# Another order of the vector, scalar and pool calls and of the loads over the first 25 blocks of a two-layer graph kernel

## The chip, the cores and the metric

The kernel runs on one core of one Trainium2 chip. The metric is the time of one execution on the device in microseconds (us); of several runs the median counts. Engines are named as the profile names them: PE (matrix multiply), DVE (vector), ACT (scalar), POOL (GpSimd) and SP, which here only issues the loads and stores.

## The reference, cut to what matters

Two graph layers act on `x` (4096 rows of 256) with a dense weighted adjacency matrix `adj` (4096 by 4096, float32).

```python
def _L0_gnn_ref(x, adj, W, b):
    deg = adj.sum(axis=1)
    dis = (deg + EPS) ** (-0.5)
    a_norm = dis[:, None] * adj * dis[None, :]
    return (a_norm @ x) @ W.T + b

h = jnp.maximum(_layernorm(x, axis=-1), 0.0)
x = x + _L0_gnn_ref(h, adj, L0_gnn_W, L0_gnn_b)
h = jnp.maximum(_layernorm(x, axis=-1), 0.0)
x = x + _L1_gnn_ref(h, adj, adj, L1_gnn_ptr, ...)   # attention: q @ k.T inside a graph, adj as bias,
                                                     # -1e6 outside the graph, softmax, @ values
```

The first layer needs all of `adj` twice: by rows, for the degrees `deg` and for the row minima and exponentials that the second layer's softmax wants for entries outside a row's own graph, and transposed, as the operand of the product `a_norm @ h`.

## The kernel before

The change touches the first half of the kernel, the **sweeps**. The node rows are 32 tiles of 128. A row number r stands for tile `r // 2 + 16 * (r % 2)`. There are 64 blocks w of the transposed matrix, each 128 rows by 2048 columns (1.05 MB); a row tile of `adj` is 2.10 MB, a group of four tiles of `x` 0.52 MB. To keep float32 accuracy, every operand is split into a high part, rounded to the multiplier's format, and a low part, the rest. Sweep v multiplies block v with the features of one row tile, in 24 matmuls of 512 columns (high by high, low by high, high by low; lines 421 to 423 in `mm3`), into the eight banks `ps0` to `ps7`. Sweeps 0, 2 use the features of row 0, sweeps 1, 3 those of row 1, sweeps 4, 6 row 2, sweeps 5, 7 row 3; from there groups of four rows: sweeps 8 to 11 and again 12 to 15 use rows 4 to 7, sweeps 16 to 23 rows 8 to 11. At the end of sweeps 1, 3, 5, 7, 11, 15, 19 and 23 the eight banks hold a partial sum that DVE adds to `aggT`; the next sweep starts in the first bank and waits for it.

Each engine has its own program, written out by hand; it does its calls strictly in that order, and semaphores alone tie the engines together. The calls that the change moves are:

- **SP**: `load_raw(w)` (block w into a ring of 6; from w = 6 it waits for the end of sweep w - 6), `load_row(r)` (row tile r; even rows share two buffers and wait for the exponentials of row r - 4, odd rows share one and wait for the sum of row r - 2), `load_x(m)`, `load_biases()`. All go through one queue in the order of issue.
- **ACT**: `split(w)` for even w (copies block w to its high part `ahi`, a ring of 4, so from w = 4 it waits for the end of sweep w - 4), `rowsum(r)` (degree of row r, line 825), `exp_row(r)` (line 832, needs the row's minimum), `scaled(r)` (two instructions: features `gf` and their high part `Ghi`, lines 847 and 852).
- **POOL**: `split(w)` for odd w (line 696), `feature_scales(m)` (three small instructions), `degree(r)` (four small instructions after `rowsum(r)`, five for rows 0 and 1, which also wait for DVE's `upper_sum(r)`), `scaled(r)` (low part `Glo` of the features, line 688).
- **DVE**: `split(w)` for every w (low part `alo`, line 1075), `gather(v, j0, j1)` (banks j0 to j1 into `aggT`, lines 1160 and 1162), `least_first(r)` and `least_second(r)` (the row's minimum over its two halves, lines 1128 to 1138), `moments(m)` (layer norm, lines 1084 and 1087), `upper_sum(r)`.

A sweep v can begin when block v's low part is there, when `Glo` of its row is there (first use) and when the bank has been gathered (first sweep into the banks):

```python
if sc == 0:
    pe.wait_ge(g_lo, r + 1)
...
elif h == 0:
    wait_lo(pe, v)
...
if first:
    bank_free(qi, j)
```

After the sweeps come the projection, the attention inside the graphs and the off-graph share, which the change leaves as they are.

Of the kernel before, what the change touches and what calls it, by code (L numbers as in the profile page):

```python
# [87 lines left out]
def gnn_kernel(nc, x, adj, adjT, W0T, b0, ptr, Wq, bq, Wk, bk, WvT, bv, out):  # L88


    with ExitStack() as ctx:
# [345 lines left out]
        def _(sp):  # L437
# [66 lines left out]
            load_raw(0); load_row(1); load_raw(1); load_raw(2); load_row(2); load_raw(3); load_row(3); load_x(1)  # L504
            load_raw(4)
            load_raw(5); load_raw(6); load_row(4); load_raw(7); load_row(5); load_raw(8); load_raw(9)
            load_row(6)
            load_biases(); load_raw(10); load_raw(11); load_row(7); load_x(2); load_raw(12); load_raw(13)
            load_row(8); load_raw(14); load_row(9)
            load_raw(15); load_row(10); load_raw(16); load_raw(17); load_row(11); load_raw(18); load_raw(19)  # L510
            load_x(3)
# [128 lines left out]
        def _(pool):  # L640
# [124 lines left out]
            feature_scales(0); degree(0); scaled(0); degree(1)  # L765
            split(1); scaled(1)
            split(3); degree(2); scaled(2); degree(3); scaled(3)
            split(5); feature_scales(1)
            split(7); degree(4); scaled(4); degree(5)
            split(9); scaled(5); degree(6)  # L770
            split(11); scaled(6); degree(7)
            split(13); scaled(7); feature_scales(2); degree(8); scaled(8)
            split(15); degree(9); scaled(9)
            split(17); degree(10); degree(11); scaled(10)
            split(19); scaled(11)
            split(21); feature_scales(3); degree(12); degree(13)
            split(23); scaled(12); scaled(13)
            split(25); degree(14); scaled(14); degree(15)
# [37 lines left out]
        def _(act):  # L816
# [73 lines left out]
            split(0, FIRST); split(0, SECOND); scaled(0); rowsum(1); scaled(1)  # L890
            split(2); exp_row(0); rowsum(2); scaled(2); rowsum(3)
            split(4); scaled(3)
            split(6); exp_row(2); rowsum(4); rowsum(5); scaled(4)
            split(8); scaled(5); rowsum(6)
            split(10); scaled(6); exp_row(4); rowsum(7)
            split(12); scaled(7); exp_row(6); rowsum(8)
            split(14); scaled(8); rowsum(9); scaled(9); exp_row(8)
            split(16); rowsum(10); rowsum(11); scaled(10)
            split(18); scaled(11)
            split(20); exp_row(10); rowsum(12); rowsum(13)  # L900
            split(22); scaled(12); scaled(13)
            split(24); exp_row(12); rowsum(14); scaled(14); rowsum(15)
            split(26); scaled(15)
# [163 lines left out]
        def _(dve):  # L1067
# [171 lines left out]
            split(0, FIRST, 1); upper_sum(1); split(0, SECOND, 2); least_first(0); least_second(0)  # L1239
            split(1)  # L1240
            split(2); gather(1, 0, 8)
            split(3); least_first(2); gather(3, 0, 3)
            split(4); gather(3, 3, 8); least_second(2); moments(1)
            split(5)
            split(6); gather(5, 0, 8)
            split(7); least_first(4); gather(7, 0, 3); least_second(4); gather(7, 3, 8)
            split(8)
            split(9); least_first(6)
            split(10)
            split(11); least_second(6)  # L1250
            split(12); moments(2)
            split(13); gather(11, 0, 8)
            split(14); least_first(8); least_second(8)
            split(15)
            split(16); gather(15, 0, 2); least_first(10); gather(15, 2, 8)
            split(17); least_second(10)
# [625 lines left out]
```

## Time and profile before

| | us |
|---|---|
| median of 3 runs | 712.09 (711.35 to 713.7) |
| the profiled execution, its own time | 711.44 |
| its span, first to last instruction | 709.6 |
| busy in the span: PE, DVE, ACT, POOL | 672.7, 585.2, 437.6, 276.8 |
| mean granted TensorE clock | 0.987 of full speed |

The span is the part of the profiled execution in which instructions ran; 1.8 us lie around it. The busy shares are means over stages with different limits: the sweeps fill the span up to about 395 us, the rest is attention. The change concerns about the first 185 us.

### The profile page before, as it was taken

Reading aid. Unit: us, or ns where it says so; the run is one execution under the profiler, and the core shown is the slowest. Engines: PE = TensorE matmul, PEld = TensorE weight load, DVE = VectorE, ACT = ScalarE, POOL = GpSimd, SP = SyncE. Lnnn points to the kernel's source line nnn. Section 1 sums busy time; section 2 is a strip of 40 time slices with the busy share of each in tenths; the row PEclk is TensorE's granted clock in tenths of the full one; section 3 lists DMA queues with packets and bytes.
Section 4 is the critical chain, followed back from the end, with each engine's and each line's share of the span. In section 5 each row is a group of like instructions: output and inputs, shape, how many; then the busy total and the mean of one; then the engine's idle time right before and its main releaser. Section 6 shows DMA issues by size and latency. Waiting matters only on the chain.

```text
span 709.6 us, 10088 instructions
## 1 busy us (share of the span) xinstructions
PE 672.7 (95%) x3733; PEld 579.2 (82%) x3733; DVE 585.2 (82%) x977; ACT 437.6 (62%) x492; POOL 276.8 (39%) x382
## 2 busy tenths in 40 slices
PE   1798699999999999999999999989999999999997
PEld 0577588788888888888888999988988988988987
DVE  4999997999999999899997678867677676676674
ACT  4768787867796877968620466646455545445543
POOL 5548463666557446475350565560000000000000
PEclk9999899999999999999999999999999999999999
DMA  8999999999999999999741122343465555565520
GB/s 320 425 421 413 411 416 385 364 406 349 416 417 411 391 420 373 410 426 379 244 147 35 41 75 91 110 157 105 178 218 183 193 183 171 181 208 160 175 82 18
DMA packets 43150, 186.48 MB, mean 263 GB/s; under 512 B 3895, under 2 KB 23512, under 8 KB 27608
## 3 DMA queue, kind: packets, MB, share of 16 engines
q1 hardware_dynamic: 43096, 185.78, 68.4%
q8 instruction: 31, 0.51, 0.3%
q14 instruction: 23, 0.19, 0.1%
HBM read 179.47 MB, written 6.29 MB: 262 GB/s over the span
## 4 chain that ended last, share of the span: by engine, by line
PE 80%; DVE 11%; DMA 4%; issue 2%; ACT 1%; POOL 1%; SPq 0%; DVEq 0%; POOLq 0%; ACTq 0%
PE ps L421 25%; PE ps L422 24%; PE ps L423 24%; PE ps L1789 4%; DVE alo L1075 3%; DMA row<-in_adj_dram 2%; DMA raw<-in_adjT_dram 2%; DVE aggT L1160 1%; DVE mn L1131 1%; DVE aggT L1162 1%; DVE mnb L1136 1%; DVE Wlo L1178 1%; PE ps L1660 1%; PE ps L1698 1%; ACT row L825 1%
## 5 line engine op out<-in xcount | busy, mean ns | idle before, releaser
L421 PE MATMUL ps<-ahi,Ghi 128*128 128x512 f32 x512 | 203.2, 397 | 26.4 <-POOL Glo L688 15.0
L422 PE MATMUL ps<-alo,Ghi 128*128 128x512 f32 x512 | 202.0, 395 | 0.0
L423 PE MATMUL ps<-ahi,Glo 128*128 128x512 f32 x512 | 201.7, 394 | 0.0
L1075 DVE TENSOR_TENSOR alo<-raw,ahi 128x2048 fp32r<-128x2048 f32 (+1 forms) x65 | 162.2, 2524 | 5.5 <-ACT ahi L840 3.5
L421 PEld LDWEIGHTS ps<-ahi,Ghi 128*128 128x128 f32 x512 | 97.9, 191 | 49.3 <-POOL Glo L688 15.1
L825 ACT ACTIVATE row<-row 128x4096 f32<-128x4096 f32 (+1 forms) x32 | 112.3, 3512 | 8.2 <-DMA row<-in_adj_dram 8.2
L423 PEld LDWEIGHTS ps<-ahi,Glo 128*128 128x128 f32 x512 | 97.8, 191 | 20.9
L422 PEld LDWEIGHTS ps<-alo,Ghi 128*128 128x128 f32 x512 | 97.9, 191 | 20.0
L696 POOL CAST ahi<-raw 128x2048 fp32r<-128x2048 f32 x32 | 69.9, 2185 | 54.2 <-PE ps L423 47.8
L840 ACT ACTIVATE ahi<-raw 128x2048 fp32r<-128x2048 f32 (+1 forms) x33 | 61.2, 1858 | 31.8 <-PE ps L423 28.5
L832 ACT ACTIVATE row<-row,nboff 128x4096 f32<-128x4096 f32 (+1 forms) x17 | 61.6, 3623 | 26.1 <-DVE nboff L1138 23.1
L421 PE MATMUL ps<-Vh,PTh 128*128 128x256 f32 x256 | 74.7, 292 | 0.3 <-DVE PTl L1446 0.2
L1027 ACT ACTIVATE PTh<-ps 128x512 fp32r<-128x512 f32 x64 | 38.0, 594 | 57.4 <-PE ps L1789 57.4
L1162 DVE TENSOR_TENSOR aggT<-aggT,ps 128x512 f32<-128x512 f32 x112 | 70.5, 681 | 2.0 <-PE ps L423 2.0
L423 PE MATMUL ps<-Vh,PTl 128*128 128x256 f32 x256 | 71.3, 279 | 0.0
L422 PE MATMUL ps<-Vl,PTh 128*128 128x256 f32 x256 | 71.3, 278 | 0.0
L701 POOL TENSOR_TENSOR dd<-nm,nmr 128x1 f32<-128x1 f32 (+1 forms) x20 | 3.9, 194 | 172.0 <-DVE nm L1319 172.0
L1446 DVE TENSOR_TENSOR PTl<-ps,PTh 128x512 fp32r<-128x512 f32 x64 | 44.2, 690 | 30.1 <-ACT PTh L1027 30.1
L421 PE MATMUL ps<-KTh,QTh 128*128 128x512 f32 (+1 forms) x160 | 61.5, 384 | 0.0
L423 PE MATMUL ps<-KTh,QTl 128*128 128x512 f32 (+1 forms) x160 | 59.1, 369 | 0.0
L422 PE MATMUL ps<-KTl,QTh 128*128 128x512 f32 (+1 forms) x160 | 59.0, 369 | 0.0
L1337 DVE CUSTOM_DVE_ANT_0 SE<-ps,adjr 128x512 f32<-128x512 f32 x64 | 43.8, 686 | 14.7 <-PE ps L423 13.7
(165 smaller groups left out, 1309.2 us busy)
## 6 DMA issues: line engine op xcount, KB each, us to landing
row<-in_adj_dram SPq DMA_DIRECT2D x30, 2048.0 KB, 11.7
raw<-in_adjT_dram SPq DMA_DIRECT2D x56, 1024.0 KB, 8.9
adjr<-in_adj_dram SPq DMA_DIRECT2D x16, 1024.0 KB, 5.6
offr<-in_adj_dram SPq DMA_DIRECT2D x15, 1024.0 KB, 5.1
raw<-in_adjT_dram SPq DMA_DIRECT2D x16, 512.0 KB, 7.2
xg<-in_x_dram SPq DMA_DIRECT2D x16, 256.0 KB, 7.6
row<-in_adj_dram SPq DMA_DIRECT2D x4, 1024.0 KB, 11.6
xa<-in_x_dram SPq DMA_DIRECT2D x4, 512.0 KB, 4.0
```

What stands on the lines that cost most here:

```text
L421: e.matmul(o, lh, rh, start=first, stop=False)
L422: e.matmul(o, lh, rl, start=False, stop=False)
L423: return e.matmul(o, ll, rh, start=False, stop=last)
L696: pool.tensor_copy(ahi[w % RING_A][:, :], raw[w % RAWS][:, :]).then_inc(hi_pool, 1)
L825: act.activation(part, part, ACT.Copy, accum_out=deg[:, col(t)]).then_inc(rowsum_done, 1)
L832: act.activation(part, part, ACT.Exp, bias=nboff[:, col(t)], scale=-OFF, accum_out=zz[:, 1, col(t)])\
L840: act.activation(ahi[w % RING_A][:, part], raw[w % RAWS][:, part], ACT.Copy).then_inc(hi_act, 1)
L1027: act.activation(PTh[q % 2][:, :], ps[4 + q % 2][:, :], ACT.Copy).then_inc(pt_hi, 1)
L1075: dve.tensor_tensor(alo[w % RAWS][:, part], raw[w % RAWS][:, part], ahi[w % RING_A][:, part].bitcast(F32), ALU.subtract).then_inc(lo_dve, 1)
L1162: dve.tensor_tensor(dst, dst, ps[j][:, :], ALU.add).then_inc(acc_done, 1)
L1337: dve.tensor_tensor_reduce(out=SE[p % 2][:, cols], in0=ps[jc][:, :], in1=adjr[p % 2][:, cols], scale=2.0, scalar=-3e38, op0=ALU.add, op1=A ...
L1446: dve.tensor_tensor(PTl[q % 2][:, :], ps[4 + q % 2][:, :], PTh[q % 2][:, :].bitcast(F32), ALU.subtract)\
```

## The change

The calls are the same ones with the same arguments, but for gathers that were cut in pieces and no longer are; the order in which four engines and the load queue take them differs up to block 25. From there on the programs are identical. The matrix engine's program is untouched. Since the loads take one line less, all later lines move up by one.

```diff
             load_x(0); load_row(0)
-            load_raw(0); load_row(1); load_raw(1); load_raw(2); load_row(2); load_raw(3); load_row(3); load_x(1)
-            load_raw(4)
-            load_raw(5); load_raw(6); load_row(4); load_raw(7); load_row(5); load_raw(8); load_raw(9)
-            load_row(6)
-            load_biases(); load_raw(10); load_raw(11); load_row(7); load_x(2); load_raw(12); load_raw(13)
-            load_row(8); load_raw(14); load_row(9)
-            load_raw(15); load_row(10); load_raw(16); load_raw(17); load_row(11); load_raw(18); load_raw(19)
-            load_x(3)
+            load_raw(0); load_row(1); load_raw(1); load_raw(2); load_raw(3); load_row(2); load_raw(4)
+            load_raw(5); load_row(3); load_x(1); load_raw(6); load_raw(7); load_row(4); load_row(5); load_raw(8)
+            load_row(6); load_raw(9)
+            load_raw(10); load_raw(11); load_x(2); load_row(7); load_raw(12); load_raw(13); load_raw(14)
+            load_row(8); load_row(9)
+            load_raw(15); load_raw(16); load_row(10); load_biases(); load_row(11); load_raw(17); load_x(3)
+            load_raw(18); load_raw(19)
...
-            feature_scales(0); degree(0); scaled(0); degree(1)
+            feature_scales(0); degree(0); degree(1); scaled(0)
             split(1); scaled(1)
-            split(3); degree(2); scaled(2); degree(3); scaled(3)
-            split(5); feature_scales(1)
-            split(7); degree(4); scaled(4); degree(5)
-            split(9); scaled(5); degree(6)
-            split(11); scaled(6); degree(7)
-            split(13); scaled(7); feature_scales(2); degree(8); scaled(8)
+            split(3)
+            split(5); degree(2); degree(3); scaled(2); scaled(3)
+            split(7); feature_scales(1); degree(4); degree(5); degree(6); scaled(4)
+            split(9)
+            split(11); scaled(5); scaled(6); degree(7); feature_scales(2); scaled(7)
+            split(13)
...
-            split(0, FIRST); split(0, SECOND); scaled(0); rowsum(1); scaled(1)
-            split(2); exp_row(0); rowsum(2); scaled(2); rowsum(3)
-            split(4); scaled(3)
-            split(6); exp_row(2); rowsum(4); rowsum(5); scaled(4)
-            split(8); scaled(5); rowsum(6)
+            split(0, FIRST); scaled(0); split(0, SECOND); rowsum(1); scaled(1)
+            split(2); exp_row(0); rowsum(2)
+            split(4); rowsum(3); scaled(2)
+            split(6); scaled(3); exp_row(2); rowsum(4); rowsum(5)
+            split(8); scaled(4); rowsum(6)
...
-            split(0, FIRST, 1); upper_sum(1); split(0, SECOND, 2); least_first(0); least_second(0)
+            split(0, FIRST, 1); split(0, SECOND, 2); upper_sum(1); least_first(0); least_second(0)
             split(1)
-            split(2); gather(1, 0, 8)
-            split(3); least_first(2); gather(3, 0, 3)
-            split(4); gather(3, 3, 8); least_second(2); moments(1)
+            split(2)
+            split(3); gather(1, 0, 8); least_first(2)
+            split(4); least_second(2); moments(1); gather(3, 0, 8)
             split(5)
-            split(6); gather(5, 0, 8)
-            split(7); least_first(4); gather(7, 0, 3); least_second(4); gather(7, 3, 8)
-            split(8)
-            split(9); least_first(6)
+            split(6)
+            split(7); gather(5, 0, 8); least_first(4)
+            split(8); least_second(4); gather(7, 0, 8)
+            split(9); moments(2)
             split(10)
-            split(11); least_second(6)
-            split(12); moments(2)
+            split(11); least_first(6); least_second(6)
+            split(12)
             split(13); gather(11, 0, 8)
-            split(14); least_first(8); least_second(8)
-            split(15)
-            split(16); gather(15, 0, 2); least_first(10); gather(15, 2, 8)
-            split(17); least_second(10)
-            split(18); moments(3)
+            split(14); least_first(8)
+            split(15); least_second(8)
+            split(16); least_first(10); gather(15, 0, 8)
+            split(17); moments(3)
+            split(18); least_second(10)
```

On POOL, before the first sweep, the program of before reads from `degree(0)` on (names end in the number of their buffer):

```order
L669 TENSOR_TENSOR deg<-deg,degb 128x1
L672 TENSOR_TENSOR deg<-deg,epsdeg 128x1
L674 TENSOR_TENSOR dis<-deg,mhalf 128x1
L679 TENSOR_TENSOR gs_133<-hs_87,dis 128x1
L682 TENSOR_TENSOR gs_133<-gs_133,hs_87 128x1
L688 TENSOR_TENSOR Glo<-gf_135,Ghi 128x256
L669 TENSOR_TENSOR deg<-deg,degb 128x1
```

and the changed one:

```order
L681 TENSOR_TENSOR gs_133<-gs_133,hs_87 128x1
L668 TENSOR_TENSOR deg<-deg,degb 128x1
L671 TENSOR_TENSOR deg<-deg,epsdeg 128x1
L673 TENSOR_TENSOR dis<-deg,mhalf 128x1
L678 TENSOR_TENSOR gs_134<-hs_87,dis 128x1
L681 TENSOR_TENSOR gs_134<-gs_134,hs_87 128x1
L687 TENSOR_TENSOR Glo<-gf_135,Ghi 128x256
```

The first `Glo`, which the first matmul of sweep 0 waits for, now stands behind the five instructions of `degree(1)`.

On DVE, around the low part of block 8 (`alo_105`; `alo_104` is that of block 7, `alo_106` of block 9), before:

```order
L1162 TENSOR_TENSOR aggT<-aggT,ps 128x512 x8
L1075 TENSOR_TENSOR alo_104<-raw_98,ahi_112 128x2048
L1128 SCALAR_TENSOR_TENSOR row_128<-penn,row_128 128x128
L1131 TENSOR_REDUCE mn<-row_128 128x1
L1162 TENSOR_TENSOR aggT<-aggT,ps 128x512 x3
L1136 TENSOR_REDUCE mnb<-row_128 128x1
L1138 TENSOR_SCALAR nboff<-mn,mnb 128x1
L1162 TENSOR_TENSOR aggT<-aggT,ps 128x512 x5
L1075 TENSOR_TENSOR alo_105<-raw_99,ahi_109 128x2048
L1075 TENSOR_TENSOR alo_106<-raw_100,ahi_110 128x2048
```

and now, from the first half of row 4's minimum on:

```order
L1127 SCALAR_TENSOR_TENSOR row_128<-penn,row_128 128x128
L1130 TENSOR_REDUCE mn<-row_128 128x1
L1074 TENSOR_TENSOR alo_105<-raw_99,ahi_109 128x2048
L1135 TENSOR_REDUCE mnb<-row_128 128x1
L1137 TENSOR_SCALAR nboff<-mn,mnb 128x1
L1161 TENSOR_TENSOR aggT<-aggT,ps 128x512 x8
L1074 TENSOR_TENSOR alo_106<-raw_100,ahi_110 128x2048
```

The low part of block 8 has moved ahead of the second half of the minimum and of all eight gathers of sweep 7; the gathers of sweep 5 stand behind the low part of block 7 now.

## Rows read from the trace of the kernel before

**Rows 1.** What PE waited for up to 330 us: total, times, longest.
```profile
PE ps L421 <- POOL Glo L688: 15.0, 1, 15.0
PE ps L421 <- issue: 5.5, 1, 5.5
PE ps L421 <- DVE alo L1075: 5.3, 3, 3.4
```
**Rows 2.** PE in time order: start, duration, matmul, idle before and its releaser.
```profile
21.66 0.79 PE L421 MATMUL ps<-ahi,Ghi 128*128 128x512 f32 x1 [15.02 <-POOL Glo L688]
...
25.64 0.39 PE L421 MATMUL ps<-ahi,Ghi 128*128 128x512 f32 x1
...
30.00 0.47 PE L421 MATMUL ps<-ahi,Ghi 128*128 128x512 f32 x1 [0.79 <-DVE alo L1075]
...
55.45 0.47 PE L421 MATMUL ps<-ahi,Ghi 128*128 128x512 f32 x1 [3.43 <-DVE alo L1075]
...
79.17 0.77 PE L421 MATMUL ps<-ahi,Ghi 128*128 128x512 f32 x1 [5.49 <-issue]
...
131.58 0.47 PE L421 MATMUL ps<-ahi,Ghi 128*128 128x512 f32 x1 [1.08 <-DVE alo L1075]
```
**Rows 3.** Stretches: length, busy PE, PEld, DVE, ACT, POOL, clock, DMA share, GB/s.
```profile
0.00:40.00 40.00, 19.84 (x89) 15.22 (x90) 29.24 (x54) 23.77 (x23) 21.42 (x34) 1.00 0.94 376
20.00:120.00 100.00, 88.63 (x363) 71.91 (x364) 93.97 (x95) 75.23 (x55) 55.53 (x62) 0.95 1.01 417
130.00:330.00 200.00, 198.90 (x876) 163.93 (x875) 196.39 (x190) 155.19 (x112) 119.12 (x126) 1.00 0.99 402
```
**Rows 4.** SP's block loads, each issued at a sweep's end, in time order.
```profile
119.65 0.34 SPq L473 DMA_DIRECT2D raw<-in_adjT_dram  x1
125.09 0.34 SPq L473 DMA_DIRECT2D raw<-in_adjT_dram  x1
```
**Rows 5.** ACT in time order: features of row 0, a row sum, block 4.
```profile
18.85 0.60 ACT L847 ACTIVATE gf<-xg,gs 128x256 f32<-128x256 f32 x1 [2.04 <-POOL gs L682]
19.48 0.42 ACT L852 ACTIVATE Ghi<-gf 128x256 fp32r<-128x256 f32 x1
...
31.40 3.62 ACT L825 ACTIVATE row<-row 128x4096 f32<-128x4096 f32 x1
...
41.46 1.92 ACT L840 ACTIVATE ahi<-raw 128x2048 fp32r<-128x2048 f32 x1 [0.22 <-DMA raw<-in_adjT_dram]
```
**Rows 6.** POOL in time order: degree of row 1 (first, last), features' low part, a cast.
```profile
21.87 0.87 POOL L669 TENSOR_TENSOR deg<-deg,degb 128x1 f32<-128x1 f32 x1 [0.26 <-ACT row L825]
...
23.98 0.19 POOL L682 TENSOR_TENSOR gs<-gs,hs 128x1 f32<-128x1 f32 x1
...
25.97 0.75 POOL L688 TENSOR_TENSOR Glo<-gf,Ghi 128x256 fp32r<-128x256 f32 x1
...
171.83 3.99 POOL L696 CAST ahi<-raw 128x2048 fp32r<-128x2048 f32 x1
```
**Rows 7.** DVE in time order.
```profile
19.80 1.23 DVE L1095 CUSTOM_DVE_ANT_0 rowjunk<-row 128x1024 f32<-128x1024 f32 x1 [1.30 <-DMA row<-in_adj_dram]
...
25.13 2.27 DVE L1136 TENSOR_REDUCE mnb<-row 128x1 f32<-128x2048 f32 x1
...
27.57 4.48 DVE L1075 TENSOR_TENSOR alo<-raw,ahi 128x2048 fp32r<-128x2048 f32 x2
31.97 4.87 DVE L1160 COPY aggT<-ps 128x512 f32<-128x512 f32 x8
...
51.46 1.40 DVE L1084 BATCH_NORM_STATS2 bnst<-xg 128x6 f32<-128x256 f32 x4
...
76.36 4.91 DVE L1075 TENSOR_TENSOR alo<-raw,ahi 128x2048 fp32r<-128x2048 f32 x2
...
171.78 6.19 DVE L1075 TENSOR_TENSOR alo<-raw,ahi 128x2048 fp32r<-128x2048 f32 x2
```
**Rows 8.** DVE's splits from 20 to 330 us as one group: busy, mean ns.
```profile
L1075 DVE TENSOR_TENSOR alo<-raw,ahi 128x2048 fp32r<-128x2048 f32 x54 | 136.1, 2550 | 5.5 <-ACT ahi L840 3.5 <-POOL ahi L696 2.0
```

More of the change, by code:

```diff
@@ L763, in chunks @@
                         split_agg(c + 3)
-            feature_scales(0); degree(0); scaled(0); degree(1)
+            feature_scales(0); degree(0); degree(1); scaled(0)
             split(1); scaled(1)
-            split(3); degree(2); scaled(2); degree(3); scaled(3)
-            split(5); feature_scales(1)
-            split(7); degree(4); scaled(4); degree(5)
-            split(9); scaled(5); degree(6)
-            split(11); scaled(6); degree(7)
-            split(13); scaled(7); feature_scales(2); degree(8); scaled(8)
[L773 to L778, printed above, removed]
+            split(3)
[4 more added lines that the diff above has]
+            split(13)
+            split(15); degree(8); degree(9); scaled(8)
+            split(17); scaled(9); degree(10); degree(11); scaled(10); scaled(11)
+            split(19)
+            split(21); feature_scales(3); degree(12)
+            split(23); degree(13); degree(14); scaled(12)
+            split(25); scaled(13); scaled(14); degree(15)
             split(27); scaled(15)
@@ L889, in _ @@
             rowsum(0); graph_rows()
-            split(0, FIRST); split(0, SECOND); scaled(0); rowsum(1); scaled(1)
-            split(2); exp_row(0); rowsum(2); scaled(2); rowsum(3)
-            split(4); scaled(3)
-            split(6); exp_row(2); rowsum(4); rowsum(5); scaled(4)
-            split(8); scaled(5); rowsum(6)
[L895 to L903, printed above, removed]
+            split(0, FIRST); scaled(0); split(0, SECOND); rowsum(1); scaled(1)
[3 more added lines that the diff above has]
+            split(8); scaled(4); rowsum(6)
+            split(10); scaled(5); exp_row(4); scaled(6); rowsum(7)
+            split(12); scaled(7); exp_row(6)
+            split(14); rowsum(8); rowsum(9)
+            split(16); scaled(8); scaled(9); rowsum(10); exp_row(8); rowsum(11)
+            split(18); scaled(10); scaled(11)
+            split(20); rowsum(12); exp_row(10); scaled(12)
+            split(22); rowsum(13)
+            split(24); scaled(13); rowsum(14); scaled(14); rowsum(15)
+            split(26); exp_row(12); scaled(15)
             split(28); exp_row(15); exp_row(14); rowsum(16)
```

## The prediction

> **What bounds the kernel now.** I read first what PE waited for, because PE is busy nearly always: up to 330 us it had a wait of 15.0 us for the first `Glo`, one of 5.5 us put down to "issue", and three for low parts, 5.3 us together [rows 1]. Then PE in time order, to see where these lie [rows 2]. The first sweep starts at 21.66. In steady flow a block load, issued when a sweep ends, follows the one before by 5.44 us [rows 4]; I take 5.45 for a sweep. Sweep 0 took 7.4: nine matmuls in 3.98 us up to 25.64, about 0.44 each, then fifteen at 5.45/24 = 0.23. The slow pace is that of the lower of the two clock levels; PE had idled 15 us. So sweep 1 was due at 29.05 and came at 30.00 (0.95 late). Sweep 5 was due at 30.0 + 4 x 5.45 = 51.8 and came at 55.45, 3.65 late, and after it eight matmuls were slow again (8 x 0.21 = 1.65). Sweep 8 was due at 73.45 and came at 79.17: 5.7 late, and ten slow matmuls (2.1). Sweep 17 was due at 130.3 and came at 131.58: 1.25. Sum of these losses behind the first matmul: 0.95 + 3.65 + 1.65 + 5.7 + 2.1 + 1.25 = 15.3. Check: 21.66 + 7.4 + 16 x 5.45 + 15.3 = 131.6.
>
> Next the stretches [rows 3]. From 20 to 120 the DMA share is 1.01 and DVE is busy 93.97 of 100; PE 88.6. From 130 to 330 PE is busy 198.9 of 200. So what can be won is these 15.3 us and part of the 15.0 ahead of them, and what sets it is in what order the saturated DMA queue and the saturated DVE serve the sweeps. Nothing after 131.58 up to 330 waits in PE.
>
> **The rules of the sum.** *Landings*: 376 GB/s up to 40 us are 15.04 MB, and from there 0.417 MB per us [rows 3]. Block 4 of before is complete at 14.68 MB of the queue, which is 39.1 us; ACT got it at 41.46 [rows 5]. So a transfer lands 2.2 us behind its place in the queue. *Durations*: DVE split 2.2 (4.48 for two), eight gathers 4.87, `moments` 1.6 (1.40 and a small instruction), half a row minimum 2.27, so `least_first` 2.5 and `least_second` 2.45 with the small ones; `upper_sum` 1.2 [rows 7]. ACT split 1.9, row sum 3.6, features 0.60 + 0.42 [rows 5]. POOL: `degree(1)` 2.3 from 21.87 to 24.17, of which its first instruction lost 0.7, so 1.6 without; `Glo` 0.75 [rows 6].
>
> *POOL against DVE*: a cast that started beside a DVE split took 3.99, and the two splits of that time 6.19 instead of 4.48 [rows 6, 7]: one waits for the other. I charge DVE with a cast of 1.9 where one is pending. The Trainium skill ("SBUF — State Buffer", Who interferes with whom) has it that a DVE instruction with two SBUF inputs and a GpSimd instruction that reads SBUF exclude each other for a whole instruction, and that issue order decides who blocks. Row and rule agree that the split is such a case; by the rule no price follows before the issue order is known, and without any such charge the gain below would come out about 3 us larger.
>
> **The change, part by part.** *The first matmul.* `Glo` of row 0 now stands behind `degree(1)`, and on ACT the features of row 0 ahead of the second half of block 0. ACT: features 18.85 to 19.8, half a block to 20.85, row sum 1 to 22.8. DVE: half split 20.9 to 22.05, `upper_sum(1)` to 23.25. POOL: `degree(1)` 23.3 to 25.0, `Glo` to 25.75. First matmul 25.8 instead of 21.66: **4.15 lost**. Bounds: 3.5 (nothing blocks) and 5 (both POOL steps meet a DVE split).
>
> *DVE from there on*, never idle: row 0's minimum to 28.2; splits 1, 2, 3 with the cast of block 3 in between, 3 x 2.2 + 1.9, to 36.8; gather(1) to 41.65; `least_first(2)` 44.15; split 4 46.35; `least_second(2)` 48.8; moments 50.4; gather(3) 55.25; splits 5 to 7 with 0.55 for a POOL instruction 62.4; gather(5) 67.25; `least_first(4)` 69.75; split 8 71.95; `least_second(4)` 74.4; gather(7) 79.25; split 9 81.45; moments 83.05; splits 10, 11 87.45; row 6's minimum 92.4; splits 12, 13 with 0.65 for POOL 97.45; gather(11) 102.3; split 14, `least_first(8)`, split 15, `least_second(8)`, split 16 113.85; a wait for row sum 10 to 115.0; `least_first(10)` 117.5; gather(15) 122.35; split 17 124.55. Before, split 9 ended at 81.27 (two splits of 4.91 from 76.36, and one end overlaps) [rows 7]: DVE itself is no faster up to there. What changes is what it does before it.
>
> *PE by these*: sweep 0 25.8; 1 33.2; 2 38.65; 3 44.1; sweep 4 due 49.55 but the first bank is gathered at 51.05 (wait 1.6); sweep 5 due 56.6, low part 57.5 (0.95); 6 63.15 (0.15, bank); 7 68.6; sweep 8 due 74.05, bank at 75.05 (1.05; its low part has been there since 72); sweep 9 due 80.55, low part 81.5 (1.0); 10 87.0; 12 98.15 (0.25, bank); 17 at 125.4. **Waits: 5.0 in place of 15.3.** The longest is 1.6; between 1.08 us of idle, after which there was no slow stretch, and 3.43, after which there was [rows 2], it is nearest the former, so no slow clock is charged. The other end is 1.65 for sweep 4 and 1.65 for one later, of which sweeps 8 and 9 hide up to 2.
>
> *Landings under the new order* (row 3 at 15.20 MB, row 6 at 25.17, block 8 at 23.07, block 9 at 26.21, block 17 at 45.78). Row 3 lands 42.6, later than before; ACT's sum of it ends at 46.2, the features of row 2 follow and `Glo` for sweep 4 is there at 48.6, before 49.55. Row 6 lands 66.5, its sum ends at 70.1, and `Glo` of row 4, which now stands behind `degree(6)`, comes at 74.3, before the bank at 75.05. Block 9 lands at 69. Block 17 lands about 116 (45.78 MB, 0.417), its low part is needed at 125. All are in time; the queue holds 1 MB or more at every wait of SP that I worked through up to block 15, so it stays saturated.
>
> *The rest of the moved calls* (the biases' load, pieces of gathers joined, row sums ahead of features from row 8 on) lie beside PE's work: DVE's splits 18 to 25 end 2 to 4 us ahead of their sweeps. If that cover is gone, they cost what DVE is late.
>
> **Sum.** -10.3 by waits, +4.15 at the start: 6.15 earlier at sweep 17. DVE's splits average 2.55 [rows 8] against 2.24 without a neighbour, 0.31 x 17 = 5.3 us over this stretch; I have charged it with 3.1. Half or less of the missing 2.2 falls where PE waits for DVE: 0.65 off. **Net -5.5.** The profiled execution took 711.44, so 705.9; its own time is 0.65 below the median 712.09, so the median becomes **706.6**.
>
> From sweep 25 on all programs are as before, and the lead stays if the loads keep up: from 130 to 330 the queue moves 402 of 417 GB/s [rows 3], which is 200 x 15/417 = 7.2 us to spare, over 5.5.
>
> **Rivals.** *(a) More contention or slow clock* (chance 0.20): POOL's casts get in first, the whole 2.2 us and one or two slow stretches reach PE: gain 0.9 to 3.5, 708.5 to 711. For it: the order on POOL packs small instructions just where DVE does splits 5 to 7 and 14. Against it: the waits of sweeps 5, 8 and 9 swallow up to 3 us of PE's own delay. *(b) Given back later* (0.12): DMA at 0.99 and DVE at 196.4 of 200 from 130 to 330 [rows 3] cannot be 5.5 earlier; rows land as before, and DVE waits for row sums. Then 2 us or less stay: 710 to 712. Against it: the 7.2 us above, and DVE's 3.6 idle plus its own lead. *(c) Slower* (0.07): the features' low part becomes the bound. `Glo` of row 4 hangs on row 6: load after `exp_row(2)`, sum, `degree(6)`, `Glo`. It has 0.7 us to spare at sweep 8 and 1 more at sweep 9. From 1.7 us on, each us late is one lost; beyond 1.7 + 5.5 = 7.2 the kernel is slower, and at 10 it is 2.8 slower (714.9). It needs the load queue to run dry before row 6, and it holds 2.4 MB (5.7 us) when `exp_row(2)` ends by my count. *(d) Gain over 8* (0.06): no charge for POOL, a shorter start: 703.
>
> **Chances.** My forecast (gain 3.5 to 8, 704.1 to 708.6) has 0.55. Each of this kernel's measurements can tell about 0.3%, 2.1 us. Faster by more: 0.55 + 0.06 + 0.15 of (a) and a little of (b), 0.78. Within: 0.14, slower 0.08. The range 703.5 to 710.3 leaves out the far end of (d), the upper part of (a) and (b), and (c).
>
> **What would show it.** First matmul at 25.8 with a wait of some 19 us for `Glo`. Waits of PE up to sweep 17 of 1 to 2 us each, none of 3 or more, and only the first slow stretch. Sweep 9 at 81 to 83, sweep 17 at 125 to 127 instead of 131.58. DVE busy over 95 of 100 from 21 to 113. After that the same gap to before up to the end. Wrong would be: a wait of over 3 us for `Glo` or for a low part at sweeps 4 to 9 (my DVE ledger or the landing of rows 3 or 6 failed), or a lead that shrinks between 130 and 330 (rival b).

## The result and the profile after

| | before | changed |
|---|---|---|
| median | 711.72 us (710.34 to 713.7, 4 runs) | 702.96 us (701.09 to 703.86, 4 runs) |
| profiled execution / its span | 711.44 / 709.6 us | 703.17 / 701.4 us |

The ratio is 0.989, with a 95% interval of 0.986 to 0.992: faster by 1.1% (the quotient of the two medians is 0.988). The forecast had the direction and the mechanism; the time is 0.5 us under the lower end of its range. As ratios to the 712.09 us that it started from, the range is 0.988 to 0.997, and the result lies at its lower end.

First the busy times on the page of the changed kernel (busy us, share of the span, instructions):

```profile
span 701.4 us, 10089 instructions
PE 667.0 (95%) x3733; PEld 574.5 (82%) x3733; DVE 582.0 (83%) x977; ACT 437.2 (62%) x492; POOL 273.0 (39%) x382
```

PE's busy time fell by 5.7 us, as it has fewer slow matmuls, and its idle time by the rest. What it waits for, the same view as [rows 1] (the lines with the changed loads are one lower):

```profile
PE ps L421 <- POOL Glo L687: 19.7, 1, 19.7
PE ps L421 <- DVE aggT L1159: 1.6, 1, 1.6
PE ps L421 <- DVE alo L1074: 1.3, 2, 0.7
PE ps L421 <- DVE aggT L1161: 0.4, 1, 0.4
```

The wait for the first `Glo` is longer by 4.7 us; the 10.8 us of the other waits have become 3.3. PE in time order, beside [rows 2]; the seventh row is the last stall of the sweeps, and the row of before that answers to it stands in a fence of its own:

```profile
26.35 0.80 PE L421 MATMUL ps<-ahi,Ghi 128*128 128x512 f32 x1 [19.71 <-POOL Glo L687]
...
51.41 0.47 PE L421 MATMUL ps<-ahi,Ghi 128*128 128x512 f32 x1 [1.62 <-DVE aggT L1159]
...
57.80 0.47 PE L421 MATMUL ps<-ahi,Ghi 128*128 128x512 f32 x1 [0.66 <-DVE alo L1074]
...
74.75 0.47 PE L421 MATMUL ps<-ahi,Ghi 128*128 128x512 f32 x1 [0.37 <-DVE aggT L1161]
...
81.14 0.47 PE L421 MATMUL ps<-ahi,Ghi 128*128 128x512 f32 x1 [0.68 <-DVE alo L1074]
...
125.10 0.39 PE L421 MATMUL ps<-ahi,Ghi 128*128 128x512 f32 x1
...
363.91 0.80 PE L421 MATMUL ps<-ahi,Ghi 128*128 128x512 f32 x1 [0.62 <-DVE alo L1074]
```

```profile
370.46 0.80 PE L421 MATMUL ps<-ahi,Ghi 128*128 128x512 f32 x1 [0.62 <-DVE alo L1075]
```

Sweep 17 begins at 125.10 without any wait, against 131.58 before: 6.5 us ahead. At the last stall the lead is 370.46 - 363.91 = 6.55 us, so in this execution the sweeps give nothing of it back. The stretches, as in [rows 3]:

```profile
20.00:120.00 100.00, 90.23 (x386) 73.14 (x387) 98.13 (x104) 82.11 (x62) 55.35 (x68) 1.00 1.01 418
130.00:330.00 200.00, 199.98 (x882) 165.10 (x881) 195.78 (x182) 159.46 (x116) 114.30 (x129) 1.00 1.00 406
```

From 20 to 120 us DVE is busy 98.1 of 100 (94.0 before) and the queue is as full as it was. DVE has the same work to do; up to sweep 9 the gain comes from what it does first. Behind sweep 9 something else keeps the lead: in the kernel before DVE stood 3.5 us for block 16, the longest of its waits between 20 and 120 us, and in the changed kernel it shows no wait from 21.5 to 120 us. Of the kernel before:

```profile
118.14 2.29 DVE L1075 TENSOR_TENSOR alo<-raw,ahi 128x2048 fp32r<-128x2048 f32 x1 [3.49 <-ACT ahi L840]
```

From 130 to 330 us the queue moves 406 instead of 402 GB/s.

The profiled execution gained 711.44 - 703.17 = 8.27 us: 6.55 up to the last stall and 1.65 behind it (span less stall: 339.1 before, 337.5 after). There the programs are the same. One place of the attention shows most of it; the two rows begin at the same matmul of both kernels, first before, then after (columns as in [rows 3]):

```profile
464.40:470.00 5.60, 5.57 (x34) 5.57 (x35) 0.17 (x1) 1.10 (x2) 2.42 (x2) 0.70 0.47 174
```

```profile
457.60:463.00 5.40, 5.27 (x45) 5.27 (x46) 0.94 (x4) 1.76 (x4) 3.45 (x3) 1.00 0.50 185
```

Both come behind an idle of 2.2 us; before, the granted clock was 0.70 after it, now 1.00: 34 matmuls in 5.6 us, which at the pace of the second row would take 4.1. Over the fourteen profiled executions here, which have one and the same attention, the part from the last stall on takes 335.5 to 339.6 us. So these 1.65 us lie within the scatter, and no run ties them to the change.

### The profile page after: what moved, and what is told of

It is laid out like the page before. It is cut to its first block, busy times and chain, and to the rows that moved or that the text cites. A ratio compares the mean times of both kernels' runs of the same rounds, so it can differ in the third digit from the quotient of the medians.

```text
span 701.4 us, 10089 instructions
## 1 busy us (share of the span) xinstructions
PE 667.0 (95%) x3733; PEld 574.5 (82%) x3733; DVE 582.0 (83%) x977; ACT 437.2 (62%) x492; POOL 273.0 (39%) x382
## 4 chain that ended last, share of the span: by engine, by line
PE 83%; DVE 12%; POOL 1%; DMA 1%; issue 1%; ACT 1%; SPq 0%; DVEq 0%; POOLq 0%; ACTq 0%
PE ps L421 26%; PE ps L422 25%; PE ps L423 25%; PE ps L1788 4%; DVE alo L1074 4%; DMA row<-in_adj_dram 1%; DVE aggT L1159 1%; DVE aggT L1161 1%; DVE mn L1130 1%; DVE mnb L1135 1%; DVE Wlo L1177 1%; PE ps L1659 1%; POOL deg L671 1%; PE ps L1697 1%; DVE rowjunk L1094 0%
## 5 line engine op out<-in xcount | busy, mean ns | idle before, releaser
L1074 DVE TENSOR_TENSOR alo<-raw,ahi 128x2048 fp32r<-128x2048 f32 (+1 forms) x65 | 159.9, 2491 | 5.1 <-ACT ahi L839 3.3
L695 POOL CAST ahi<-raw 128x2048 fp32r<-128x2048 f32 x32 | 70.9, 2219 | 52.2 <-PE ps L423 35.5
L831 ACT ACTIVATE row<-row,nboff 128x4096 f32<-128x4096 f32 (+1 forms) x17 | 61.6, 3622 | 18.1 <-DVE nboff L1137 16.7
## 6 DMA issues: line engine op xcount, KB each, us to landing
raw<-in_adjT_dram SPq DMA_DIRECT2D x56, 1024.0 KB, 10.2
```

The lines of the kernel that those rows point to most:

```text
L695: pool.tensor_copy(ahi[w % RING_A][:, :], raw[w % RAWS][:, :]).then_inc(hi_pool, 1)
L831: act.activation(part, part, ACT.Exp, bias=nboff[:, col(t)], scale=-OFF, accum_out=zz[:, 1, col(t)])\
L1074: dve.tensor_tensor(alo[w % RAWS][:, part], raw[w % RAWS][:, part], ahi[w % RING_A][:, part].bitcast(F32), ALU.subtract).then_inc(lo_dve, 1)
```

## The experiments

Theory A is the prediction's: DVE is saturated up to sweep 9, and the change takes row minima and gathers out of the way of low parts that PE wants first. The rivals are named in the expectations.

**Whose order carries the gain.** Six kernels mix the two versions by whole programs; the programs that the change touches are those of DVE, ACT and POOL and the order of the loads. The edits are subsets of the diff that stands ahead; of each, a few lines.

DVE alone: all of DVE's changed order in the kernel before.

```diff
-            split(2); gather(1, 0, 8)
+            split(2)
...
-            split(7); least_first(4); gather(7, 0, 3); least_second(4); gather(7, 3, 8)
+            split(7); gather(5, 0, 8); least_first(4)
```

> The kernel before with the changed order of DVE alone. Theory A (DVE's ledger to block 9, then ACT's place for block 16): sweep 9 at 80 to 81; then the old ACT order still has exp_row(8) ahead of its copy of block 16, so DVE waits 3 us or more for it, as in the run of the two moves, and sweep 17 comes at 127 to 130; 1 to 4 us of gain, 706 to 709 where before is 710. Theory D (DVE's order is the whole of it): sweep 17 at 125 or earlier, 702 to 704.

Measured: 711.02 us, ratio 1.0004 (0.9993 to 1.0015). Sweep 9 begins at 82.06, 4.8 us earlier than in the kernel before (86.82), and all of it is lost at sweep 16. DVE and ACT of this kernel, in time order:

```profile
109.63 2.28 DVE L1136 TENSOR_REDUCE mnb<-row 128x1 f32<-128x2048 f32 x1
111.94 0.21 DVE L1138 TENSOR_SCALAR nboff<-mn,mnb 128x1 f32<-128x1 f32 x1
117.85 2.29 DVE L1075 TENSOR_TENSOR alo<-raw,ahi 128x2048 fp32r<-128x2048 f32 x1 [5.69 <-ACT ahi L840]
121.45 0.29 DVE L1128 SCALAR_TENSOR_TENSOR row<-penn,row 128x128 f32<-128x128 bf16 x1 [1.31 <-ACT row L825]
```

```profile
112.19 3.73 ACT L832 ACTIVATE row<-row,nboff 128x4096 f32<-128x4096 f32 x1 [1.08 <-DVE nboff L1138]
115.83 0.18 ACT L832 ACTIVATION_READ_ACCUMULATOR row<-row,nboff 128x1 f32 x1
115.91 1.90 ACT L840 ACTIVATE ahi<-raw 128x2048 fp32r<-128x2048 f32 x1
117.72 3.61 ACT L825 ACTIVATE row<-row 128x4096 f32<-128x4096 f32 x1
```

```profile
124.80 0.47 PE L421 MATMUL ps<-ahi,Ghi 128*128 128x512 f32 x1 [4.41 <-DVE aggT L1162]
```

ACT's old program has `exp_row(8)` ahead of `split(16)`. The exponentials wait for DVE's minimum at 111.94, then the split, then DVE: 5.7 us in which the saturated engine has nothing to do. Then it waits for the sum of row 10 too, the partial sum of sweep 15 is added late, and PE waits 4.4 us and runs slowly for seven matmuls.

The loads alone, and DVE's old order in the changed kernel:

```diff
-            load_raw(0); load_row(1); load_raw(1); load_raw(2); load_row(2); load_raw(3); load_row(3); load_x(1)
+            load_raw(0); load_row(1); load_raw(1); load_raw(2); load_raw(3); load_row(2); load_raw(4)
```

> The kernel before with the changed order of the loads alone. Theory A: no gain; ACT's sum of row 3, which stands ahead of its copy of block 4, waits for row 3 until about 42 instead of 37.5, so the low part of block 4 comes some 4 us later and PE waits there: 712 to 717. Theory B: 703 to 707.

```diff
-            split(7); gather(5, 0, 8); least_first(4)
+            split(7); least_first(4); gather(7, 0, 3); least_second(4); gather(7, 3, 8)
```

> The changed kernel with DVE's old order. Theory A: sweep 8 waits for its low part until about 79 to 81 again, the late start is hidden in the waits, 710 to 714. Theory B: loads, ACT and POOL keep the gain, 703 to 706.

Measured: 711.87 us, 1.0029 (1.0007 to 1.0051), for the loads alone; 713.99 us, 1.0041 (1.0023 to 1.0059), without DVE's part. Both have the old waits at sweeps 5 and 8, 3.5 and 5 to 5.7 us. The loads alone begin to lose earlier than expected: block 3 lands sooner, POOL's cast of it (at 27.50 instead of 32.18) falls beside DVE's low parts of blocks 1 and 2, which take 5.95 instead of 4.48 us, and PE waits 2.4 us at sweep 1 with slow matmuls behind it. Block 4's copy is 4.5 us later, as expected, but PE, late already, waits only 0.4 for it. Of the second kernel:

```profile
59.42 0.47 PE L421 MATMUL ps<-ahi,Ghi 128*128 128x512 f32 x1 [3.53 <-DVE alo L1074]
...
81.67 0.77 PE L421 MATMUL ps<-ahi,Ghi 128*128 128x512 f32 x1 [5.65 <-issue]
```

So within this change DVE's order is necessary, and by the run before it is not sufficient. The old loads in the changed kernel:

```diff
-            load_raw(5); load_row(3); load_x(1); load_raw(6); load_raw(7); load_row(4); load_row(5); load_raw(8)
+            load_raw(5); load_raw(6); load_row(4); load_raw(7); load_row(5); load_raw(8); load_raw(9)
```

> The changed kernel with the old order of the loads. Theory A: block 4 lands at 41.3 instead of 36, still before DVE takes it at 44.4; sweeps 4, 5, 8, 9 within 1 us of the changed kernel, total within 2 us of it. Theory B (the loads are needed): 3 us or more slower than it.

Measured: 705.58 us, 0.9927 (0.9906 to 0.9948). That is 3.5 us more than the changed kernel on the same chip (702.07, below), so theory B's number is met and A's is not. Sweep 9 comes at 82.37, 1.6 us later than in that run, and the last stall at 367.18, 2.6 later; 1.9 of it is there by sweep 17. The small waits from 214 to 257 us are not the loads' doing alone: the unaltered changed kernel has one of them too, 0.59 us at 234.45. The loads are worth some 3 us here, but only on top of the rest.

ACT's old order in the changed kernel, and DVE's and ACT's changed orders together in the kernel before:

```diff
-            split(2); exp_row(0); rowsum(2)
-            split(4); rowsum(3); scaled(2)
+            split(2); exp_row(0); rowsum(2); scaled(2); rowsum(3)
+            split(4); scaled(3)
```

> The changed kernel with ACT's old order; DVE, POOL and the loads as changed. Theory A (behind sweep 9 DVE can go on only if ACT gives it block 16 and the sum of row 10, which the old ACT order puts behind the exponentials of row 8): DVE idles 4 to 6 us for block 16 near 111 to 117 us and again for row sum 10; the partial sum of sweep 15 is added late, PE waits 3 to 5 us at sweep 16 and runs slowly for a few matmuls after it; 706.5 to 709.5. Theory B (ACT's order is not what matters, the lead hangs on DVE, POOL and the loads): sweep 17 stays near 125 and the time at 702 to 704.

Measured: 714.89 us, 1.0046 (1.0032 to 1.0061), worse than A said. The stall for block 16 is there (DVE idles 6.5 us, PE waits 5.05 at sweep 16, at 129.77), but A had missed an earlier one:

```profile
42.87 0.60 ACT L846 ACTIVATE gf<-xg,gs 128x256 f32<-128x256 f32 x1 [6.77 <-POOL gs L681]
...
47.43 1.90 ACT L839 ACTIVATE ahi<-raw 128x2048 fp32r<-128x2048 f32 x1
```

```profile
49.36 2.43 DVE L1074 TENSOR_TENSOR alo<-raw,ahi 128x2048 fp32r<-128x2048 f32 x1 [5.42 <-ACT ahi L839]
```

```profile
56.55 0.76 PE L421 MATMUL ps<-ahi,Ghi 128*128 128x512 f32 x1 [6.22 <-DVE aggT L1159]
```

ACT's old program makes the features of row 2 ahead of block 4's split, and they hang on POOL's `degree(2)`, which the changed POOL does only behind `split(5)`. ACT waits 6.8 us with block 4 behind it, DVE 5.4, PE 6.2.

```diff
-            split(14); scaled(8); rowsum(9); scaled(9); exp_row(8)
-            split(16); rowsum(10); rowsum(11); scaled(10)
+            split(14); rowsum(8); rowsum(9)
+            split(16); scaled(8); scaled(9); rowsum(10); exp_row(8); rowsum(11)
```

> The kernel before with the changed orders of DVE and ACT together; POOL and the loads as before. Theory A: the two programs are each other's condition, and POOL and the loads give little: the wait at sweep 16 is gone, sweep 17 begins at 125 to 127, 702.5 to 706. Theory B: the loads and POOL's order are needed too: rows or features come late against the new order, a wait of 3 us or more stands in PE between sweeps 4 and 17, 708 to 712.

Measured: 717.19 us, 1.0079 (1.0058 to 1.0101), slower than both theories. Here ACT's new program meets POOL's old one:

```profile
111.37 0.75 POOL L688 TENSOR_TENSOR Glo<-gf,Ghi 128x256 fp32r<-128x256 f32 x1 [5.66 <-ACT Ghi L852]
112.07 1.89 POOL L696 CAST ahi<-raw 128x2048 fp32r<-128x2048 f32 x1
```

```profile
113.99 2.29 DVE L1075 TENSOR_TENSOR alo<-raw,ahi 128x2048 fp32r<-128x2048 f32 x1 [6.98 <-POOL ahi L696]
```

POOL's old program has the low part of row 8's features ahead of `split(15)`; ACT now makes these features only behind `split(16)`. POOL waits, DVE stands for 7.0 us, and sweep 16 waits 4.1 us again. So my theory of one missing partner fell in this form: ACT's order and POOL's belong together too. POOL's order alone, in either kernel, was not run.

**Which calls.** Two moves on DVE alone, in the kernel before: the low part of block 5 ahead of a minimum, that of block 8 ahead of a gather and a minimum.

```diff
-            split(4); gather(3, 3, 8); least_second(2); moments(1)
-            split(5)
+            split(4); gather(3, 3, 8)
+            split(5); least_second(2); moments(1)
...
-            split(7); least_first(4); gather(7, 0, 3); least_second(4); gather(7, 3, 8)
-            split(8)
+            split(7); least_first(4)
+            split(8); gather(7, 0, 8); least_second(4)
```

> The kernel before with two moves on DVE alone: the low part of block 5 ahead of least_second(2) and moments(1), the low part of block 8 ahead of the gathers of sweep 7 and of least_second(4). Theory A (what counts is which DVE work stands ahead of the low parts that PE wants next; DVE's total up to the low part of block 9 is the same): first matmul at 21.7 as before, sweep 5 on time at about 52, sweep 8 at 70 to 71, sweep 9 at about 79.5 after a wait of 3 us for its low part, gain about 6 us, 703 to 708. Theory B (the order of the loads carries the gain, since the queue is saturated up to 118 us): at most 1 us, 710.5 to 712.5.

Measured: 707.37 us, 0.9933 (0.9909 to 0.9958); the profiled execution took 711.73, the longest of the six. The waits of 3.4 and 5.5 us at sweeps 5 and 8 are gone, the longest up to sweep 8 is now 1.0, and sweep 9 starts at 80.61, 6.2 us earlier than before. What comes next is late by this order: a wait of 3.8 us at sweep 9 with twelve slow matmuls behind it, and DVE waits 3.5 us for block 16 behind the same exponentials, so that sweep 17 waits 2.2. In this execution the lead at the last stall is only 0.2 us.

Then, on top of DVE's changed order (711.02 us), one exchange on ACT, and a second one:

```diff
-            split(14); scaled(8); rowsum(9); scaled(9); exp_row(8)
-            split(16); rowsum(10); rowsum(11); scaled(10)
+            split(14); scaled(8); rowsum(9); scaled(9)
+            split(16); exp_row(8); rowsum(10); rowsum(11); scaled(10)
```

> The kernel before with DVE's changed order, and on ACT one pair exchanged: the split of block 16 ahead of the exponentials of row 8, which still stand ahead of row sum 10. Theory A, worked out from the trace of the DVE-only run: ACT splits block 16 at 111 to 113 instead of 116 to 118, so DVE's first wait of 5.7 us nearly goes, but row sum 10 still ends only at about 120.4 instead of 121.3, and DVE waits for that instead; sweep 16 still waits 3 to 4 us; 709 to 711. Rival (block 16 alone is what is late): the wait at sweep 16 is under 1 us and the time is 705 to 707.5.

```diff
-            split(14); scaled(8); rowsum(9); scaled(9); exp_row(8)
-            split(16); rowsum(10); rowsum(11); scaled(10)
+            split(14); scaled(8); rowsum(9); scaled(9)
+            split(16); rowsum(10); exp_row(8); rowsum(11); scaled(10)
```

> As the run before, and the sum of row 10 ahead of the exponentials of row 8 as well: ACT takes block 16, row sum 10, exponentials of row 8, row sum 11; all else of ACT, POOL and the loads as before. Theory A: row sum 10 ends near 116.7, DVE adds the partial sum of sweep 15 from about 119, sweep 16 waits less than 1 us and there is no slow stretch there; a small wait of up to 1 us may stand at sweep 17; 705 to 707.5. Rival (the whole of ACT's order or the loads are needed): row loads slip behind the later exponentials and the time stays at 709 to 712.

Measured: 710.16 us, 0.998 (0.9967 to 0.9993), and 706.80 us, 0.9936 (0.9913 to 0.9958), both as theory A had it. DVE with one exchange, and with two:

```profile
113.94 2.97 DVE L1075 TENSOR_TENSOR alo<-raw,ahi 128x2048 fp32r<-128x2048 f32 x1 [0.81 <-ACT ahi L840]
121.24 0.29 DVE L1128 SCALAR_TENSOR_TENSOR row<-penn,row 128x128 f32<-128x128 bf16 x1 [4.33 <-ACT row L825]
```

```profile
113.41 2.96 DVE L1075 TENSOR_TENSOR alo<-raw,ahi 128x2048 fp32r<-128x2048 f32 x1 [0.80 <-ACT ahi L840]
117.01 0.29 DVE L1128 SCALAR_TENSOR_TENSOR row<-penn,row 128x128 f32<-128x128 bf16 x1 [0.64 <-ACT row L825]
```

With the first exchange block 16 is in time, and the wait moves to the next thing that ACT owes DVE, the sum of row 10: 4.3 us. With the second it is down to 0.64, sweep 16 does not wait, and sweep 17 waits 0.45. Two exchanged calls on ACT are what lets DVE's order give something.

**The start, and further in the same direction.** The changed kernel with the old order at the very start, so that the first `Glo` is not behind `degree(1)`:

```diff
-            feature_scales(0); degree(0); degree(1); scaled(0)
+            feature_scales(0); degree(0); scaled(0); degree(1)
...
-            split(0, FIRST); scaled(0); split(0, SECOND); rowsum(1); scaled(1)
+            split(0, FIRST); split(0, SECOND); scaled(0); rowsum(1); scaled(1)
...
-            split(0, FIRST, 1); split(0, SECOND, 2); upper_sum(1); least_first(0); least_second(0)
+            split(0, FIRST, 1); upper_sum(1); split(0, SECOND, 2); least_first(0); least_second(0)
```

> The changed kernel with the old order of the first calls on ACT, POOL and DVE, so that the first Glo no longer stands behind degree(1). First matmul at 21.7 instead of 26.35. Theory A (DVE's ledger sets sweeps 4, 5, 8 and 9): only what DVE starts earlier comes back, about 1 us, 701 to 703; the waits at sweeps 1 to 5 grow by some 3.5 us. Rival C (the late start is a loss of its own): all 4.7 us come back, 697.5 to 699.5.

Measured: 700.58 us, 0.9859 (0.9836 to 0.9882).

```profile
21.98 0.80 PE L421 MATMUL ps<-ahi,Ghi 128*128 128x512 f32 x1 [15.34 <-POOL Glo L687]
...
31.77 0.47 PE L421 MATMUL ps<-ahi,Ghi 128*128 128x512 f32 x1 [1.57 <-DVE alo L1074]
...
50.29 0.47 PE L421 MATMUL ps<-ahi,Ghi 128*128 128x512 f32 x1 [1.95 <-DVE aggT L1159]
...
80.01 0.47 PE L421 MATMUL ps<-ahi,Ghi 128*128 128x512 f32 x1 [0.58 <-DVE alo L1074]
```

The start is 4.4 us earlier; at sweep 9 1.1 of it is left and at the last stall (363.30) 0.6, no more than two executions of the changed kernel differ by there. PE waits for DVE at sweeps 1 and 4 instead, and runs slowly behind the second of these waits. The late start of the changed kernel is nearly free.

The changed kernel itself on another chip, to see how far such numbers repeat:

> The changed kernel once more, on one chip with the others. First matmul at 26 to 26.5, sweep 9 at 81, sweep 17 at 125, the end of the sweeps 6.5 us ahead of before. The rest of the gain in the first comparison, 1.65 us, came in the attention, which no one changed, where before had eight slow matmuls: if that is chance, the gain here lies between 6.5 and 8.5 us and the attention's stretch differs between runs of one and the same program.

Measured: 702.07 us, 0.9875 (0.9856 to 0.9894), waits of 0.8, 0.66, 0.38 and 0.7 us at sweeps 4, 5, 8 and 9. The kernel with the old start, 0.9859, cannot be told from it. In this execution the lead is 7.2 us at sweep 17 (124.38) and 5.9 at the last stall (364.60), so 1.3 are given back between them. The interval stands for a gain of 7.5 to 10.2 us, more than these sweeps show; the profiled execution, 704.65, is the longest of the four, and where the others gain more was not traced.

On top of the old start, gathers ahead of low parts and second halves of the minima later on DVE, and on POOL the low part of row 4's features ahead of `degree(6)`; of the edit:

```diff
-            split(3); gather(1, 0, 8); least_first(2)
-            split(4); least_second(2); moments(1); gather(3, 0, 8)
-            split(5)
+            split(3); least_first(2)
+            split(4); gather(3, 0, 8)
+            split(5); least_second(2); moments(1)
```

> The kernel with the old start, and on DVE the gathers of sweeps 1, 3, 5, 7 and 11 ahead of the split and of the second half-minima behind them, features' low part of row 4 ahead of degree(6) on POOL. Theory A: the same DVE work, but PE waits less for a bank: sweep 4 at 46, sweep 9 at 76 to 78, sweep 13 at 100; 2 to 3 us faster than the one with the old start alone, 697 to 699. Rival E (row minima come too late, the exponentials and with them the loads of rows 6 and 8 slip): the same as the one with the old start or slower, 700 to 704.

Measured: 709.17 us, 0.9972 (0.9955 to 0.999); nearly the whole gain is lost. What POOL and ACT waited for up to 330 us in this kernel:

```profile
POOL ahi L695 <- DMA raw<-in_adjT_dram: 25.0, 6, 8.9
```

```profile
ACT row L831 <- DVE nboff L1137: 29.2, 8, 7.3
```

In the kernel with the old start alone these are 21.0 and 13.0 us (16.7 and 16.7 in the changed kernel). A minimum that comes later makes the exponentials late. These hold the row's buffer, and the next row's load stops the queue of blocks behind it: SP's row loads wait 42.2 us for exponentials, 14.0 the longest, against 28.6 and 7.1 with the old start alone. They also stand ahead of row sums in ACT's program: the sum of row 6 ends 3 us later (74.0 instead of 70.9), and with it what POOL does behind `degree(6)`; PE waits 3.3 us for `Glo` of row 5 at 81.94. How the loss divides between the two was not separated. A minimum can be moved behind the low parts only as far as ACT and the load queue allow.

## Why the prediction was right, and where it was off

- **The mechanism held.** Sweep 9 was said for 81.55 and came at 81.14; the low part of block 9 was to end at 81.45 and did at 81.0. DVE of the changed kernel, beside [rows 7]:

```profile
69.28 2.28 DVE L1074 TENSOR_TENSOR alo<-raw,ahi 128x2048 fp32r<-128x2048 f32 x1
71.48 2.28 DVE L1135 TENSOR_REDUCE mnb<-row 128x1 f32<-128x2048 f32 x1
...
73.92 4.86 DVE L1161 TENSOR_TENSOR aggT<-aggT,ps 128x512 f32<-128x512 f32 x8
78.70 2.29 DVE L1074 TENSOR_TENSOR alo<-raw,ahi 128x2048 fp32r<-128x2048 f32 x1
```

  Block 8's low part (the first row) is ready 3 us before its sweep; before, it came behind the gather and the minimum. As said, DVE is no faster to block 9, only in another order.
- **The waits came nearly as sized.** The prediction counts how much later a sweep begins than 5.45 us behind the last one. For sweeps 4, 5, 6, 8, 9, 12 it has 1.6, 0.95, 0.15, 1.05, 1.0, 0.25; counted so, 1.8, 0.95, 0.1, 0.5, 0.95, 0.25 came (for sweep 9, by the rows of the result: 81.14 - 74.75 - 5.45 = 0.94). The idle in brackets is less, 1.62, 0.66, 0.37 and 0.68 at sweeps 4, 5, 8 and 9, mostly because it begins where the row of the last matmul ends, 0.39 us behind its start, while the next start is due after 0.23. None reached 3 us, and up to sweep 17 only the start was slow, as said: by the pace of its matmuls, 0.43 us each, for the column of the granted clock reads 1.00 there, in this kernel as in the one before.
- **The start.** 26.35 instead of 25.8, a loss of 4.7 that is inside the bounds of 3.5 to 5. `degree(0)` was held by DVE's work of that time for 4.45 us in its second instruction (before, for 3.50 in its fourth), with three small instructions still to come in place of one, so that row 0's features began some 0.6 later; the sum had taken their time from before. Sweep 0 itself took 7.0 instead of 7.4. By the run with the old start it hardly mattered: the sum booked 4.15 us as lost, and getting them back is worth 0.6 to 1.1, because PE then waits for DVE at the next sweeps. The books came out right, since the waits of sweeps 4 to 9 were reckoned from DVE's own times.
- **The deduction of 0.65 us for contention did not appear.** The charges in the ledger (splits 1 to 3 with a cast between them: 3 x 2.2 + 1.9 = 8.5 charged, 8.40 in the row below) were enough. By the Trainium skill ("SBUF — State Buffer", Who interferes with whom) a DVE instruction with two SBUF inputs, here the split, and a GpSimd instruction that reads SBUF, here the cast, exclude each other for a whole instruction; the row agrees.

```profile
28.74 8.40 DVE L1074 TENSOR_TENSOR alo<-raw,ahi 128x2048 fp32r<-128x2048 f32 x3
```

- **The loads.** Row 3 was said for 42.6 and its sum began at 41.83, row 6 for 66.5 and came at 66.01, block 17 for 116 and its cast began at 115.80. The rule of a place in the queue and 2.2 us behind it holds to 0.8 us. `Glo` of row 4 was there at 73.5, ahead of the bank, so rival (c) had nothing.
- **The term that was mis-sized.** Sweep 17 was due at 125.4, and 0.65 later with the deduction; it came at 125.10. That gives a lead of 6.5 in place of 5.5, so what was sized wrong is above all the 0.65 for contention. The other 1.65 us of the profiled execution lie behind the last stall, which the sum did not have. 6.55 + 1.65 = 8.2 of the 8.27; the rest is outside the span. So the time came out at the number of rival (d), 703, but that is luck: of its reasons only the charge for POOL has a part in it, 0.65, while the start was longer, not shorter, and 1.65 us lie within the scatter. Rivals (a) and (b) had nothing either: no wait of 3 us behind the start, and the lead was 6.5 at sweep 17 and 6.55 at the last stall (7.2 and 5.9 in the second execution).
- **What the prediction did not see**: how narrow the success was. It reckoned DVE's ledger with ACT and POOL in time, one wait for row sum 10 apart. The runs show that this holds only where the partners are moved in step. DVE's order without ACT's gives 0.0%, and four mixed versions are 0.3 to 0.8% slower than no change. Not every part is needed for some gain: with the old loads 0.7% is left, and DVE's order with two exchanges on ACT has 0.6%.

What stays open: why the kernel with DVE's order and two exchanges on ACT reaches 0.9936 and the changed one 0.9875 to 0.9889. The lead at the last stall differs by 1.9 to 2.6 us; the rest of the difference was not traced, nor how much of it POOL's order and the loads each have.

## What to carry to other kernels

Where one saturated engine serves another, write its ledger and put first what the bottleneck will wait for next; the total need not change. Then read, for each instruction that it now reaches earlier, which call of the other engines feeds it and what stands ahead of that call: an order is worth only as much as the slowest of its suppliers. An earlier start gains nothing where the next wait on the saturated engine takes it back.

## What the runs showed of the hardware

The clock after a short idle is not a matter of the idle's length alone. Two kernels that are identical up to there, on two chips, waited 2.89 us each at sweep 4, at 51.6. The four microseconds after it, first in the kernel with DVE's order alone, then in the one with one exchange (columns as in [rows 3]):

```profile
51.60:55.60 4.00, 3.99 (x18) 3.29 (x19) 4.00 (x8) 4.00 (x3) 2.53 (x2) 1.00 1.03 436
```

```profile
51.60:55.60 4.00, 4.00 (x11) 3.19 (x12) 4.00 (x8) 4.00 (x3) 1.55 (x2) 0.60 1.02 434
124.60:128.60 4.00, 4.00 (x18) 3.29 (x19) 4.00 (x8) 3.83 (x7) 3.48 (x6) 1.00 1.03 432
```

The granted clock was 1.00 in the one and 0.60, largely the lower level of 1.2 GHz, in the other: 18 matmuls against 11, some 1.6 us. In the second kernel a wait of 3.20 us at 124.59 left the clock at 1.00 (the last row), while in the kernel with the old start a wait of 1.95 us was followed by 0.61. Of the waits at sweeps 1 to 59 in these fourteen executions, those up to 1.88 us never lost the clock and those from 3.82 always did; of the thirteen between 1.95 and 3.56, nine did. So a term for the slow clock behind a wait of 2 to 3 us is a chance, not a price.

The wait at sweep 60 is another case: 0.4 to 0.6 us only, and yet nine of the fourteen executions run slowly behind it, the kernel before among them (first row below), while five keep 1.00. What PE did just ahead of it is also unlike the other waits: twenty matmuls of one column, in some 2.3 us (the last of them in the second row). Whether that is the cause, no run shows.

```profile
370.46:374.46 4.00, 4.00 (x11) 3.22 (x12) 4.00 (x4) 0.00 (x0) 0.00 (x0) 0.59 0.00 0
```

```profile
369.26 0.58 PE L1639 MATMUL ps<-bcols,bqwide 128*128 128x1 f32 x4
```

And a small POOL instruction can be held by a whole row of DVE instructions: `degree(0)`'s addition of 128 x 1 took 0.19 us before (there a later one of its chain took 3.50), 0.56 with the gathers first, where none of the chain took over 0.94, 4.45 in the changed kernel (first row below) and 5.65 with DVE's order alone. Beside it stand the same 16 DVE instructions of `penn` and half a split (both halves with DVE's order alone), and in the last two kernels, as in the one before, the held instruction ends 0.06 us behind the split (18.25 and 18.19 in the rows below). Which one is held is not set by the order of the calls: in the second execution of the changed kernel the addition took 0.19 and a later one 3.49. The kernel with the gathers first has the old start too, and its first matmul came at 18.99 against 21.98.

```profile
13.80 4.45 POOL L671 TENSOR_TENSOR deg<-deg,epsdeg 128x1 f32<-128x1 f32 x1
```

```profile
16.99 1.20 DVE L1074 TENSOR_TENSOR alo<-raw,ahi 128x1024 fp32r<-128x1024 f32 x1
```
